# The modulation of an adaLN transformer layer is fetched and multiplied in two parts

**Profile.** How to read it: one execution, slowest core, us unless ns; L and a number is a source line. 1 busy time by engine, 2 the same in 40 slices (tenths; PEclk the granted TensorE clock), 3 DMA queues, 4 the chain that set the end, 5 groups by cost and what they waited for, 6 DMA issues and landing times. The chain is left out here.

```text
span 3136.5 us, 41501 instructions
## 1 busy us (share of the span) xinstructions
PE 3077.2 (98%) x15564; PEld 2103.1 (67%) x15564; DVE 1878.3 (60%) x3184; ACT 1516.8 (48%) x2852; POOL 1418.8 (45%) x489
## 2 busy tenths in 40 slices
PE   6999899999999999999999999999999999999998
PEld 4777655555555555555555554778888888888887
DVE  4444788888888888888888882743332323323232
ACT  3333176666666666666666666543222222222221
POOL 2223088888888888888888885000000000000000
PEclk8999999999999999999999999999999999999999
DMA  6666568888888888888888875762211112111111
GB/s 236 188 193 203 145 128 174 182 181 174 186 182 175 182 181 183 177 182 180 184 180 179 178 162 147 256 217 81 88 44 61 61 48 71 45 60 61 47 57 34
DMA packets 148776, 446.40 MB, mean 142 GB/s; under 512 B 26849, under 2 KB 44513, under 8 KB 113378
## 3 DMA queue, kind: packets, MB, share of 16 engines
q0 software_dynamic: 28592, 204.48, 31.6%
q1 hardware_dynamic: 118930, 239.25, 25.8%
q10 hardware_dynamic: 1056, 0.00, 0.0%
HBM read 166.85 MB, written 80.21 MB: 79 GB/s over the span
## 5 line engine op out<-in xcount | busy, mean ns | idle before, releaser
L1211 DVE TENSOR_REDUCE mxp<-pmax 128x1 f32<-128x512 f32 x1968 | 1202.8, 680 | 245.0 <-PE pmax L987 244.8
L1158 ACT ACTIVATE prob<-pexp 128x512 f32<-128x512 f32 x2023 | 1021.2, 624 | 403.1 <-PE pexp L1036 399.8
L987 PE MATMUL pmax<-k,q 96*128 96x512 f32 x1968 | 813.3, 413 | 4.6 <-PEq L429 4.6
L1036 PE MATMUL pexp<-q,k 98*128 98x512 f32 x2023 | 805.7, 400 | 10.6 <-ACT prob L1158 9.9
L51 PE MATMUL pproj<-h2f,w 128*128 128x512 f32 x3072 | 717.5, 389 | 0.0
L51 PEld LDWEIGHTS pproj<-h2f,w 128*128 128x128 f32 x3072 | 576.5, 188 | 119.7 <-issue 0.3
L1288 POOL TENSOR_TENSOR gsum<-gsum,prob 128x2048 f32<-128x2048 f32 x127 | 583.6, 4595 | 37.3 <-ACT prob L1158 27.8
L987 PEld LDWEIGHTS pmax<-k,q 96*128 96x128 f32 x1968 | 375.0, 191 | 284.1 <-DVE mxp L1211 169.2
L1047 PE MATMUL pctx<-prob,v 128*32 128x512 f32 x4096 | 496.5, 601 | 0.0
L1288 POOL TENSOR_TENSOR gsum<-prob 128x2048 f32<-128x2048 f32 x96 | 458.7, 4778 | 44.3 <-ACT prob L1158 44.2
L1036 PEld LDWEIGHTS pexp<-q,k 98*128 98x128 f32 x2023 | 382.8, 190 | 136.0 <-ACT prob L1158 21.7
(11 more groups left out here) (134 smaller groups left out, 1659.6 us busy)
## 6 DMA issues: line engine op xcount, KB each, us to landing
gsum<-prob POOLq DMA_DIRECT2D x187, 1024.0 KB, 7.4
w<-w_scratch SPq DMA_DIRECT2D x128, 256.0 KB, 2.6
q<-q_scratch SPq DMA_DIRECT2D x96, 256.0 KB, 4.4
k<-k_scratch SPq DMA_DIRECT2D x96, 256.0 KB, 6.2
q_scratch<-obq SPq DMA_DIRECT2D x32, 512.0 KB, 5.1
k_scratch<-obq SPq DMA_DIRECT2D x32, 512.0 KB, 3.7
xin<-in_L_attn_query_dram SPq DMA_DIRECT2D x8, 1024.0 KB, 9.3
v_scratch<-vst SPq DMA_DIRECT2D x8, 1024.0 KB, 5.8
```

Source lines behind the costliest of these rows:

```text
L987: pe.matmul(pmax[:, bank, :], qst[slot][0:KR, qt * P:(qt + 1) * P], kst[slot][0:KR, kc * TOK:(kc + 1) * TOK], start=True, stop=True).then_ ...
L1036: pe.matmul(score_bank(g, n), kst[slot_of(g)][:, kt * P:(kt + 1) * P], qst[slot_of(g)][:, j * TOK:(j + 1) * TOK], start=True, stop=True).t ...
L1158: act.activation(prob_tile(g, kt)[:, j * TOK:(j + 1) * TOK], score_bank(g, n), ACT.Exp, scale=SCALE).then_inc(exp_done, 1)
L1211: dve.tensor_reduce(mxp[:, par, u // QJ, u % QJ:u % QJ + 1], pmax[:, bank, :], X, ALU.max).then_inc(mx_done, 1)
```

**Old kernel.**

| what | before |
|---|---|
| median of three runs | 3136.89 us (3132.02 to 3137.76) |
| profiled execution, its own time | 3138.33 us |
| its span in the profile | 3136.5 us |
| TensorE busy, matmuls | 3077.2 us, 98% |
| VectorE, ScalarE, GpSimd busy | 60%, 48%, 45% |
| first matmul of `project_qkv` | at 49.18 us |
| DMA in 0 to 20 us, in 20 to 40 us | 327 GB/s, 310 GB/s |

**Reference program.**

```python
mod = (silu(c) @ wmod).reshape(B, 6, 1, 512)            # wmod is 512 x 3072
sa, ca, ga, sb, cb, gb = (mod[:, i] for i in range(6))
ga = (2 * (ga >= 0) - 1) * maximum(abs(ga), 0.25)       # and gb in the same way
h = layernorm(x) * (1 + ca) + sa
x = x + ga * attention(h)        # h @ Wqkv.T, softmax per head, @ Wproj.T + bproj
h = layernorm(x) * (1 + cb) + sb
x = x + gb * ffn(h)              # fwht(silu(h @ W1.T) * (h @ W3.T)) @ W2.T
```

**Modification.** The columns of wmod for sa and ca (`NOW` = 2 of 6 vectors) are fetched and multiplied in `prepare`; the other four come by DMAs of their own and are multiplied behind result 2 of the first tile, turned behind result 3. The gains are made by VectorE there too. The output weights' transposes are put elsewhere, buffers change places, the second token tile is loaded before the rest of wmod, and the first result of a tile waits for h chunk by chunk, with full and low part made alternately in tile 0.

```diff
+NOW = 2
+SPARE = 832
...
+        natp = sb("natp", [P, DC, D])
+        wm = sb("wm", [P, DC, NOW * D])
+        sb("spare_again", [P, SPARE])
+        rest = keep["rest"] = sb("rest", [P, DC, (6 - NOW) * D])
         nat = sb("nat", [P, DC, QKV, D])
...
-                    sp.dma_start(wm[:, k, :], ins["wmod"][k * P:(k + 1) * P, :]).then_inc(wm_in[k], 16)
+                    sp.dma_start(wm[:, k, :], ins["wmod"][k * P:(k + 1) * P, 0:NOW * D]).then_inc(wm_in[k], 16)
+
+                def load_mod_rest(k):
+                    sp.dma_start(rest[:, k, :], ins["wmod"][k * P:(k + 1) * P, NOW * D:]).then_inc(keep["rest_in"], 16)
...
-                load_mod(0)
-                load_mod(1)
                 sp.dma_start(natp[:, :, :], ins["wproj"].rearrange("(j p) n -> p j n", p=P)).then_inc(natp_in, 16)
-                load_mod(2)
-                load_mod(3)
+                for k in range(DC):
+                    load_mod(k)
+                load_tokens(sp, ins, keep["xin"], 1).then_inc(keep["x_in"][1], 16)
+                for k in range(DC):
+                    load_mod_rest(k)
                 sp.dma_start(had[:, :], ins["hadamard"]).then_inc(keep["had_in"], 16)
-                load_tokens(sp, ins, keep["xin"], 1).then_inc(keep["x_in"][1], 16)
...
-                    for i, kinds in enumerate((SHIFTS, (GA, GB))):
-                        for g, x in enumerate(kinds):
-                            last = pe.matmul(ps[g * HD:(g + 1) * HD, i, :], sc[:, k, :],
-                                             wm[:, k, WMOD_AT[x] * D:(WMOD_AT[x] + 1) * D],
-                                             start=(k == 0), stop=(k == DC - 1))
+                    for g, x in enumerate((SA, CA)):
+                        last = pe.matmul(ps[g * HD:(g + 1) * HD, 0, :], sc[:, k, :],
+                                         wm[:, k, WMOD_AT[x] * D:(WMOD_AT[x] + 1) * D], start=(k == 0), stop=(k == DC - 1))
                     last.then_inc(mod_mm, 1)
...
-                    pe.wait_ge(out_hi, DC)
-                    pe.wait_ge(out_lo, DC)
                     for c in range(DC):
-                        last = pe.transpose(by_chunk(ps[:, MOD_BANK, :])[:, c, :], mod[:, c * P:(c + 1) * P], ident[:, :])
+                        last = pe.transpose(by_chunk(ps[:, MOD_BANK, :])[:, c, 0:NOW * HD], mod[0:NOW * HD, c * P:(c + 1) * P],
+                                            ident[0:NOW * HD, 0:NOW * HD])
...
+                turn_out(0)
+                turn_out(1)
                 pe.wait_ge(row_hi, QKV * DC)
                 pe.wait_ge(row_lo, QKV * DC)
                 turn_tokens(pe, pt, xn, ident, keep["normed"], keep["turned"], 0)
                 pe.wait_ge(silu_done, 1)
-                modulate(0)
-                modulate(1)
-                for j in range(DC):
-                    turn_out(j)
-                modulate(2)
-                modulate(3)
+                for k in range(DC):
+                    modulate(k)
+                turn_out(2)
+                turn_out(3)
                 turn_mod()
...
-                for j in range(DC):
-                    out_high(j)
+                out_high(0)
+                out_high(1)
                 act.wait_ge(mod_mm, DC)
-                act.activation(mod[:, :], ps[:, 0, :], ACT.Copy).then_inc(mod_read, 1)
-                act.activation(graw[:, :], ps[0:2 * HD, 1, :], ACT.Copy).then_inc(mod_read, 1)
+                act.activation(mod[0:NOW * HD, :], ps[0:NOW * HD, 0, :], ACT.Copy).then_inc(mod_read, 1)
+                out_high(2)
+                out_high(3)
                 act.wait_ge(mod_turned, 1)
-                for g, x in enumerate(SHIFTS):
+                for g, x in enumerate((SA, CA)):
                     src = by_chunk(ps[:, MOD_BANK, :])[:, :, g * HD:g * HD + B]
...
                     out_low(j)
-                dve.wait_ge(mod_read, 2)
-                link(dve.tensor_scalar(gsign[:, :], graw[:, :], 0.0, 2.0, ALU.is_ge, ALU.mult))
-                link(dve.scalar_tensor_tensor(out=graw[:, :], in0=gsign[:, :], scalar=-1.0, in1=graw[:, :],
-                                              op0=ALU.add, op1=ALU.mult))
-                link(dve.tensor_scalar(graw[:, :], graw[:, :], 0.25, None, ALU.max))
-                dve.scalar_tensor_tensor(out=gain[:, :], in0=gsign[:, :], scalar=-1.0, in1=graw[:, :],
-                                         op0=ALU.add, op1=ALU.mult).then_inc(keep["gains_done"], 1)
 
...
+                def modulate_rest():
+
+                    pe.wait_ge(keep["rest_in"], 16 * DC)
+                    for k in range(DC):
+                        for g, x in enumerate(REST):
+                            at = (WMOD_AT[x] - NOW) * D
+                            last = pe.matmul(pt[g * HD:(g + 1) * HD, 0, :], sc[:, k, :], rest[:, k, at:at + D],
+                                             start=(k == 0), stop=(k == DC - 1))
+                    last.then_inc(rest_mm, 1)
+
+                def turn_rest():
+
+                    pe.wait_ge(rest_read, 2)
+                    for c in range(DC):
+                        last = pe.transpose(pt[:, 1, c * P:c * P + 2 * HD], mod[2 * HD:4 * HD, c * P:(c + 1) * P],
+                                            ident[2 * HD:4 * HD, 2 * HD:4 * HD])
+                    last.then_inc(rest_turned, 1)
...
+                    pe.wait_ge(rest_taken, 2)
...
-                    if j == 0:
-                        pe.wait_ge(h_hi, DC * (t + 1))
-                        pe.wait_ge(h_lo, DC * (t + 1))
                     if n >= BANKS:
                         pe.wait_ge(out_hi, n - BANKS + 1)
                         pe.wait_ge(out_lo, n - BANKS + 1)
                     terms = [(c, x, y) for c in range(DC) for x, y in TERMS]
                     for m, (c, x, y) in enumerate(terms):
+                        if j == 0 and m % len(TERMS) == 0:
+                            pe.wait_ge(h_hi, DC * t + c + 1)
+                            pe.wait_ge(h_lo, DC * t + c + 1)
...
+                        if t == 0 and j == REST_MM:
+                            modulate_rest()
+                        if t == 0 and j == REST_TURN:
+                            turn_rest()
...
+                        if t == 0 and j == REST_MM:
+                            act.wait_ge(rest_mm, 1)
+                            act.activation(mod[2 * HD:4 * HD, :], pt[2 * HD:4 * HD, 0, :], ACT.Copy).then_inc(rest_read, 1)
+                            act.activation(graw[:, :], pt[0:2 * HD, 0, :], ACT.Copy).then_inc(rest_read, 1)
+                        if t == 0 and j == REST_TURN:
+                            act.wait_ge(rest_turned, 1)
+                            turned_rest = pt[:, 1, :].rearrange("p (c m) -> p c m", c=DC)
+                            act.activation(shift[:, SB, :].rearrange("p (c b) -> p c b", b=B), turned_rest[:, :, 0:B],
+                                           ACT.Copy).then_inc(rest_taken, 1)
+                            act.activation(scale1[:, CB, :].rearrange("p (c b) -> p c b", b=B), turned_rest[:, :, HD:HD + B],
+                                           ACT.Identity, bias=one[:, 0:1]).then_inc(rest_taken, 1)
                         if j == MID + 1 and t + 1 < TILES:
...
-                    for c in range(DC):
+                    def whole(c):
                         dve.wait_ge(h_hi, DC * t + c + 1)
                         dve.tensor_scalar(full[:, c, :], pt[:, c, :], scale1[:, CA, B * c + b:B * c + b + 1],
                                           shift[:, SA, B * c + b:B * c + b + 1], ALU.mult,
                                           ALU.add).then_inc(h_full, 1)
-                    for c in range(DC):
+
+                    def low(c):
                         dve.wait_ge(h_full, DC * t + c + 1)
                         dve.tensor_tensor(ht[:, t % 2, LO, c, :], full[:, c, :], ht[:, t % 2, HI, c, :],
                                           ALU.subtract).then_inc(h_lo, 1)
+
+                    for c in range(DC):
+                        whole(c)
+                        if t == 0:
+                            low(c)
+                    for c in range(DC):
+                        if t:
+                            low(c)
+
+                def gains():
+
+                    dve.wait_ge(rest_read, 2)
+                    dve.tensor_scalar(gsign[:, :], graw[:, :], 0.0, 2.0, ALU.is_ge, ALU.mult).then_inc(gain_step, 1)
+                    dve.wait_ge(gain_step, 1)
+                    dve.scalar_tensor_tensor(out=graw[:, :], in0=gsign[:, :], scalar=-1.0, in1=graw[:, :],
+                                             op0=ALU.add, op1=ALU.mult).then_inc(gain_step, 1)
+                    dve.wait_ge(gain_step, 2)
+                    dve.tensor_scalar(graw[:, :], graw[:, :], 0.25, None, ALU.max).then_inc(gain_step, 1)
+                    dve.wait_ge(gain_step, 3)
+                    dve.scalar_tensor_tensor(out=gain[:, :], in0=gsign[:, :], scalar=-1.0, in1=graw[:, :],
```

(57 more changed lines are left out.)

**Outcome.** Change in run time: -0.44%.

| what | before | after |
|---|---|---|
| median, five runs each | 3136.89 us (3132.02 to 3137.76) | 3121.84 us (3120.7 to 3123.3) |
| ratio | | 0.9956, 95% interval 0.9941 to 0.997 |
| profiled execution, its own time | 3138.33 us | 3122.56 us |
| span in the profile | 3136.5 us | 3120.7 us |
| TensorE busy, matmuls | 3077.2 us | 3070.9 us |

The kernel is faster by 15.1 us, twice what was forecast, and outside the range.

A forecast was written before the change was run, and what follows sets the result against it. TensorE, busy for 98% of the span, was taken to set the end. Terms of 8.0 + 3.8 - 3.9 = 7.9 us, of which 7.4 were let through, gave 3129.5 us, range 3124.5 to 3134.5.

The forecast's parts named there:

- The step that failed: Whole kernel: TensorE busy for 98% of the span, so gain possible only in the first 50 us, where it waits.
- Preparation: Before the first tile: one modulation stretch of about 3.6 us, no gain chain; first ht near 34.8, 8.0 us earlier.
- The last link: End of preparation: after ScalarE's mod copy and two high parts, the turned vectors and the exit, about 0.8 us.
- The finer waits: Start of first tile: first nine matmuls run while VectorE still makes the low parts; 3.8 us of 11.8 us earlier.
- The moved modulation: First tile: half the old modulation, about 3.6 us, and four transposes add 3.9 us; data should land before 40.
- the net forecast of 7.4 us: Whole kernel: of the summed 7.9 us nearly all comes through, 7.4 us, as TensorE bounds the later stages; 3129.5 us.
- The way to a slower kernel: First tile: gain operations beside butterflies, plus ScalarE's copies, delay evictions; TensorE stalls some 10 us: 3139; slower 0.04.

**Why the prediction was wrong: it summed the order of the work and left out where the buffers came to lie.**

**The main cause of the outcome.** The kernel became 15.1 us faster (3136.89 to 3121.84), and two causes of about equal size stand behind it. The order of the work gives 8.4 us: the changed kernel with ht (the modulated h, an operand of every matmul of the projection) and the buffers behind it shifted by 32 bytes took 3128.53 us. The place in memory where ht starts gives the other half: the changed kernel is 6.7 us quicker than that one, and in the kernel before, moving ht by 32 bytes to a multiple of 128 gave 3129.27 us against 3136.93, that is 7.7 us. With ht 96 bytes beyond a multiple of 128, the projection's matmuls started 233.4 ns after each other. With ht at a multiple it is 227.5 ns. The projection has 1,152 of them, in which TensorE hardly ever waits. The 95% intervals of 8.4 and 7.7 us are wide (4.4 to 10.4 and 3.5 to 9.4), but the distances account for 6.3 us of the start of ht in themselves.

**The step that failed** is the prediction's claim that the change can gain only in the first 50 us, where TensorE waits. It took the time of a matmul as fixed in the stages where TensorE never waits. The diff did list moved buffers, but the prediction had no term for them; they gave 6.7 to 7.7 us. An engine that is busy for 98% of the span is at its limit only as long as each of its instructions takes what it must. In the trace of the kernel before there was a sign: ps_qkv<-ht,wqk at a mean of 401 ns and pproj<-h2f,w at 389 ns, with the same 128x512 shape. But with ht at its new place the first mean fell only to 397 ns, so most of that gap has other reasons, the nine matmuls at the lower clock among them. The clean sign was the even distance inside the groups, 233 ns against 227 ns in the feed-forward part.

**Preparation, 8.0 us forecast.** The first ht came 8.3 us earlier (42.85 to 34.51). The modulation took 3.82 us instead of 7.6 us in two stretches, two output transposes ran at 21.93 us in time that TensorE had spent waiting, and the gain chain no longer held up the start. The size was right within the scatter of single executions: with the new order the first ht came at 33.6 to 34.5 us in four traces, with the old at 41.9 and 42.9 us in two. The last link was not the forecast one. ScalarE's turned vectors were ready at 33.6 us, and what ended last was VectorE's low part of the output weights, at 34.21 us.

**The finer waits, 3.8 us forecast.** With the old waits put back in the changed kernel it took 3124.94 us, so they give 3.1 us. By the traces of the two, 3.0 us. The first matmul does come 3.8 us earlier after the first ht (2.50 us instead of 6.33), but 0.8 us goes back. The first nine matmuls, which now stop for each chunk, take 4.3 us instead of 3.9. The 26 behind them take 6.3 us instead of 5.9, as the granted clock stayed at its lower level until 41.9 us, 4.9 us after the first matmul; with the old waits it rose after 3.8 us. The first of these losses belongs to the sparse start. The second need not: with ht shifted by 64 bytes, and the finer waits kept, the clock rose 3.7 us after the first matmul.

**The moved modulation, 3.9 us forecast.** It took 3.64 us behind the third result and its transposes 0.46 us behind the fourth, with TensorE never waiting for the data (landed by 35.5 us) or for ScalarE's copies. This was right, and the net forecast of 7.4 us lies beside the lead of 7.6 us late in tile 0 and 8.4 us for the change without its address.

**The way to a slower kernel**, that VectorE's gain operations run beside the GpSimd butterflies, grow long and make TensorE stall, came true in half. The four operations took 1.57, 2.77, 2.49 and 0.68 us, 7.5 us together, where two of them took 0.42 and two 0.68 before. One of the four in the trace of the kernel before:

```profile
41.42 0.42 DVE L284 TENSOR_SCALAR graw<-graw 64x512 f32<-64x512 f32 x1
```

The Trainium skill, "SBUF — State Buffer", Terms, says that VectorE and GpSimd share a pair of SBUF ports, and that the one that comes second is blocked for the other's whole instruction. The trace agrees: the first three were stretched while a butterfly ran (57.21 to 62.46 us for the last pair), and the fourth, which began at 62.77 us, took its old 0.68 us. They delayed VectorE's part in two evictions (reading results out of the result banks) to 63.38 us, but TensorE did not wait between 41 and 116 us: there are four result banks.

**How far the gain came through.** The lead was 14.6 us at the end of the projection and 15.8 us at the end of the span. It moved by a microsecond or two at the change from one stage to the next. From the last matmul of the projection to the end the six traces of all kernels take 2761.5 to 2763.4 us, so a difference of 1.2 us there needs no cause in the change.

**What to carry to other kernels.**

When a change adds, drops or re-orders buffers, compare the start of each matmul operand modulo 128 bytes before and after, even if the diff is about something else: a 4-byte column ahead of it, which takes 32 bytes, is enough. This was tried for one float32r buffer, with the other operand at a multiple of 128. In a stage where TensorE never waits, read the distance between matmuls of equal shape in different stages. A stage that is some nanoseconds slower may have a gain that no re-ordering finds. It need not: in the last tile of the projection the distance is 231 to 235 ns wherever ht starts. And price a waiting preparation by the chain that ends last. Here that held within the scatter of executions, about a microsecond.

**What the runs showed of the hardware that was not expected.**

- For float32r matmuls of 128x512 with all 128 rows, the distance depends on where the operand starts in the partition. With ht at a multiple of 128 bytes it is 227.5 and 228.1 ns (streamed, weights); at 64 beyond, 229.8 and 233.3 ns; at 32 beyond (in the new order) 233.0 and 233.4 ns; at 96 beyond (in the old order) 233.4 and 233.1 ns. The last tile, with other matmuls among these, is the exception: 231 to 235 ns at every start. The Trainium skill, "SBUF — State Buffer", Specifications (TRN2), gives cachelines of 16 bytes. All these starts are multiples of 16, so by that figure alone they should read alike; the measurement decides, and they do not.
- The plain float32 matmuls of the W2 fold, whose streamed operand w2t moved from 96 bytes beyond a multiple of 128 to a multiple of 128, kept their distance of 429 ns.
- At the start of the projection the granted clock was at its lower level (1.2 GHz) and rose to the upper one (2.4 GHz) 3.7, 3.4 and 3.8 us after the first matmul in the three traces in which the matmuls came without stops, and 4.9, 4.7 and 3.7 us after it in the three with stops between the chunks. So the stops may put off the rise, but one of these runs shows it without delay.
